# Six passes of small attention on eight cores: last quantised chunk scaled on VectorE, quantised keys masked on ScalarE, the first mask in four 32-row products, and a new order

## The chip, the cores and the metric

The kernel runs on the 8 cores of one Trainium2 chip. Each core holds 2 of the 16 batches and all of the weights; the cores don't exchange anything. The metric is the device time in microseconds of the slowest core.

## What is computed

Sequences of 128 tokens by 256 features, 16 heads of 16 features, go through eight steps: a cross attention with a mask over the batch (RMS norms), one with weights as a mask (layer norm behind it), two quantised attentions (self, then cross), a gated feed-forward, a cross attention, a self attention with a pair mask, and a feed-forward. The quantised attention, which the change touches most:

```python
def _fq(x, delta, zp, n_bits):
    xi = _round_ste(x / delta) + zp
    xq = jnp.clip(xi, 0.0, 2.0 ** n_bits - 1.0)
    return (xq - zp) * delta
...
sim = jnp.einsum('bhid,bhjd->bhij', _fq(q, dq, 128.0, 8), _fq(k, dk, 128.0, 8)) * SCALE
attn = jax.nn.softmax(sim, axis=-1)
out = jnp.einsum('bhij,bhjd->bhid', _fq(attn, dw, 0.0, 8), _fq(v, dv, 128.0, 8))
```

and in the first attention `scores = jnp.where(context_mask[:, None, None, :], scores, -jnp.inf)` ahead of the softmax.

## The kernel before, in words

The eight steps are passes 0 to 7 (`PASSES`): attentions in 0 to 3, 5 and 6, feed-forwards in 4 (gated) and 7. The quantised ones are passes 2 and 3. The two batches of a core, 0 and 1, go through the same steps as two chains, and each engine takes steps of both in turn. Each chain has four PSUM banks; a chunk `c` of four heads has bank `c` of its batch.

All engines walk one list, `ORDER`, which `make_order` (L272) makes from a table of words, `SCHEDULE` (L209): `1exp0` is the next step `exp`, chunk 0, of batch 1. An engine does those steps for which it has a function, in the order of the table, and each step waits on the semaphores of what it reads. So the table sets every engine's queue, and a step whose input is late holds up everything behind it on its engine.

An attention's steps: PE multiplies for keys, queries and values (`k`, `q`, `v`: L590, L620). Keys are spread over pairs of heads by a 0/1 column (`keep_keys`, `k_keep`, L1000: DVE), so that a score product of 32 rows (L676) gives two heads; four such products on four row strips fill four banks. In a pass with a mask, a 128-row product of the identity and the mask's row (`mask`, L645, product at L659) first puts the bias into each bank. Then, by chunk: `max` on DVE (L1072), `clamp` (L1081, L1083), four exponentials on ACT (`exp`: L863, with sums L860 in the quantised passes), the transposes on PE (`flip`, L691), their way back to SBUF (`evac`, `first`: L1110 to L1115, L870), the product with the values (`values`: L706, L711). Behind them come `lift`, `back`, `share`, `attend` (float passes) or `average` (quantised), the output projection `out` (L736), `sum` (L1154) and the statistics of the next norm, whose power is on POOL (L1212), then `norm` (z, L1044), `turn` (L634) and hT in two halves, one on ACT (L836) and one on DVE (L1055).

In the quantised passes ACT rounds keys, values and queries to int8 (`k_int` L826, `v_int` L831, `q_int` L843). After a chunk's exponentials DVE inverts the sums (L1089), makes the factor (`scale`, L1096), POOL multiplies the chunk of 512 columns by it (`weigh`, L1234), and DVE rounds (`round`, L1103) ahead of the transposes.

Where PE has nothing to do the table puts products of no use (`rest`, `stir`, `churn`, all L778, 28 in all: 3 at the start, 24 in passes 2 and 3, 1 at pass 7), each a 128x512 product into a free bank.

## Time and profile before

| what | value |
|---|---|
| median of 3 runs | 200.62 us (200.46 to 201.19) |
| the profiled execution | 201.83 us |
| its span on the slowest core (core 3) | 200.0 us |
| spans of the eight cores | 195.5 to 200.0 us |
| busy: PE, DVE, ACT, POOL | 166.2, 130.0, 110.0, 40.7 us |
| start of the first gates of pass 4, batch 0, core 3 | 113.19 us |

The span goes from the first to the last instruction of one core in one execution. Busy time of an engine is the sum of its instructions without overlaps. PE's clock is granted by a throttle; a share of 1.00 is 2.4 GHz, 0.50 is 1.2 GHz. What an idle engine waited for is taken from semaphore events.

### The profile page before, as it was taken

What the parts mean: (1) busy time and instruction counts of PE and PEld (TensorE: products, weight loads), DVE (VectorE), ACT (ScalarE), POOL (GpSimd) and SP (SyncE); (2) the same over time, 40 slices, a digit from 0 to 9 for tenths busy, and PEclk for the clock granted to TensorE, in tenths of its full rate; (3) what the DMA queues carried; (4) which work ended last, traced back from release to release, by engine and by line L of the source; (5) the groups of instructions that cost most, each with busy time, mean ns of one, the idle gap of its engine ahead of it and who ended that gap; (6) DMA issues with size and microseconds to landing.
All of it is one profiled execution on the core that took longest, in us unless ns stands there. A gap on an engine that the chain in (4) does not pass through costs nothing.

```text
span 200.0 us, 3749 instructions; the slowest of 8 cores (195.5 to 200.0 us)
## 1 busy us (share of the span) xinstructions
PE 166.2 (83%) x1357; PEld 123.8 (62%) x1357; DVE 130.0 (65%) x416; ACT 110.0 (55%) x378; POOL 40.7 (20%) x56
## 2 busy tenths in 40 slices
PE   2488999999977676599587899999978978889994
PEld 1174776855645373367245799898757647457993
DVE  4238796869976758989968855727558485653300
ACT  1402798149721478954878570049736675487340
POOL 4102000220021143660346440300030012010300
PEclk9999999999996979999979999999999999999999
DMA  5499999999500000000000000000000000000000
GB/s 109 91 245 239 301 333 351 285 343 309 205 0 0 2 0 3 2 0 3 0 0 0 7 0 0 0 3 0 3 2 0 3 0 0 0 5 0 0 29 26
DMA packets 5955, 14.49 MB, mean 72 GB/s; under 512 B 1072, under 2 KB 4144, under 8 KB 4912
## 3 DMA queue, kind: packets, MB, share of 16 engines
q1 hardware_dynamic: 5360, 14.11, 23.5%
q8 instruction: 11, 0.18, 0.3%
q10 hardware_dynamic: 576, 0.13, 0.3%
q14 instruction: 8, 0.07, 0.1%
HBM read 13.98 MB, written 0.26 MB: 71 GB/s over the span
## 4 chain that ended last, share of the span: by engine, by line
PE 58%; DVE 17%; ACT 13%; DMA 5%; issue 3%; SPq 1%; POOL 1%; DVEq 0%
PE ps L753 11%; PE ps L590 10%; ACT prob L863 9%; PE ps L768 7%; PE ps L691 5%; DMA prob<-in_ctx 5%; PE ps L736 5%; PE ps L676 4%; PE ps L620 4%; DVE neg_max_raw L1072 4%; PE ps L711 3%; PE ps L659 2%; PE ps L634 2%; PE ps L706 1%; DVE probT L1110 1%
## 5 line engine op out<-in xcount | busy, mean ns | idle before, releaser
L863 ACT ACTIVATE prob<-ps,neg_max 128x128 f32<-128x128 f32 x128 | 35.0, 421 | 1.3 <-DVE neg_max L1083 0.9
L1212 POOL TENSOR_TENSOR rstd<-var_eps,power 128x1 f32<-128x1 f32 x18 | 10.2, 565 | 111.1 <-DVE var_eps L992 88.5
L860 ACT ACTIVATE prob<-ps,neg_max,d_score 128x128 f32<-128x128 f32 x64 | 28.3, 479 | 4.3 <-DVE neg_max L1081 4.3
L1072 DVE TENSOR_REDUCE neg_max_raw<-ps 128x4 f32<-128x512 f32 x40 | 26.6, 683 | 5.4 <-PE ps L676 5.4
L753 PE MATMUL ps<-hT,w 128*128 128x128 f32 x192 | 23.3, 277 | 0.3 <-ACT hT L836 0.3
L753 PEld LDWEIGHTS ps<-hT,w 128*128 128x128 f32 x192 | 22.3, 192 | 1.5 <-issue 1.3
L691 PE MATMUL ps<-ident,prob 128*128 128x128 f32 x128 | 19.1, 281 | 2.3 <-ACT prob L863 2.2
L590 PE MATMUL ps<-hT,weights 128*128 128x128 f32 x128 | 20.7, 317 | 0.3 <-ACT hT L836 0.2
L1234 POOL TENSOR_TENSOR prob<-prob,prob_scale 128x512 f32<-128x512 f32 x16 | 17.5, 1092 | 16.2 <-DVE prob_scale L1096 16.1
L590 PEld LDWEIGHTS ps<-hT,weights 128*128 128x128 f32 x128 | 19.6, 229 | 1.9 <-issue 1.4
L836 ACT ACTIVATE hT<-ps,fvec 128x128 f32<-128x128 f32 x14 | 6.2, 445 | 25.5 <-PE ps L634 25.5
L691 PEld LDWEIGHTS ps<-ident,prob 128*128 128x128 f32 x128 | 13.8, 141 | 7.3 <-ACT prob L863 5.9
L768 PE MATMUL ps<-w,prob 128*128 128x256 f32 x64 | 14.8, 381 | 0.0
L860 ACT ACTIVATION_READ_ACCUMULATOR prob<-ps,neg_max,d_score 128x1 f32 x64 | 14.5, 227 | 0.0
L736 PE MATMUL ps<-weights,attT 128*128 128x256 f32 x48 | 12.9, 392 | 1.5 <-DVE attT L1146 0.8
L768 PEld LDWEIGHTS ps<-w,prob 128*128 128x128 f32 x64 | 11.7, 190 | 1.8 <-DVE prob L1182 0.5
L896 ACT ACTIVATE prob<-ps,fvec 128x128 f32<-128x128 f32 x32 | 9.0, 372 | 5.9 <-PE ps L753 5.9
L1228 POOL TENSOR_TENSOR x<-x,rvec 128x256 f32<-128x256 f32 x14 | 10.0, 724 | 11.0 <-PE ps L634 11.0
L711 PE MATMUL ps<-probT,v_float 128*32 128x128 f32 x256 | 10.9, 281 | 0.1
L1154 DVE TENSOR_TENSOR x<-ps,x 128x256 f32<-128x256 f32 x12 | 5.1, 422 | 8.5 <-PE ps L736 8.5
L736 PEld LDWEIGHTS ps<-weights,attT 128*128 128x128 f32 x48 | 8.2, 189 | 3.8 <-ACT attT L881 1.6
L676 PE MATMUL ps<-k_heads,qT 32*128 32x256 f32 x128 | 9.7, 406 | 0.5 <-issue 0.5
(118 smaller groups left out, 277.9 us busy)
## 6 DMA issues: line engine op xcount, KB each, us to landing
weights<-in_attention_weights SPq DMA_DIRECT2D x5, 1024.0 KB, 17.4
w<-in_L_xattn_ff_w SPq DMA_DIRECT2D x1, 2048.0 KB, 25.1
w<-in_L_xattn_w SPq DMA_DIRECT2D x2, 1024.0 KB, 16.8
rvec<-in_row_constants SPq DMA_DIRECT2D x1, 1664.0 KB, 12.7
weights<-in_attention_weights SPq DMA_DIRECT2D x4, 256.0 KB, 9.4
w<-in_L_xattn_ff_w SPq DMA_DIRECT2D x1, 1024.0 KB, 27.8
prob<-in_ctx SPq DMA_DIRECT2D x2, 128.0 KB, 6.7
x<-in_x SPq DMA_DIRECT2D x2, 128.0 KB, 6.8
```

The source lines that it names most:

```text
L590: last = pe.matmul(dst(mt), weights[:, a.index, which, kt, mt * P:(mt + 1) * P], src[:, kt, :], start=(kt == 0), stop=(kt == KT - 1))
L676: last = pe.matmul(bank(b, r)[:, kt * HC * S:(kt + 1) * HC * S], q[strip, kt, :], k_heads_of(a, b)[strip, kt, :, :], start=(a.mask is None ...
L691: last = pe.transpose(dst[:, j, :], src[:, c * CH + j, :], one[:, :])
L711: last = pe.matmul(pv(b, c // 2)[j * STRIP:(j + 1) * STRIP, c % 2 * S:(c % 2 + 1) * S], v_float[b][:, h, :], probT[b][:, slot, :], start=T ...
L736: last = pe.matmul(y_out(b), attT[b][:, kt, :], weights[:, a.index, 3, kt, :], start=(kt == 0), stop=(kt == KT - 1))
L753: last = pe.matmul(dst[:, j * S:(j + 1) * S], w1[f.index][:, kt, c0:c0 + P], hT[b][:, kt, :], start=(kt == 0), stop=(kt == KT - 1))
L768: last = pe.matmul(down_out(f, b), hidden[b][:, m, :], w2[f.index][:, m, :], start=(m == 0), stop=(m == MT - 1))
L860: last = act.activation(prob[b][:, h, :], src, ACT.Exp, bias=bias, scale=d_score[:, i:i + 1], accum_out=sums[b][:, h:h + 1])
L863: last = act.activation(prob[b][:, h, :], src, ACT.Exp, bias=bias)
L1072: dve.tensor_reduce(dst[b][:, hs], heads_of(chunk_bank(b, c)), AX_X, ALU.max, negate=True).then_inc(done[b], 1)
L1212: pool.tensor_tensor(rstd[b][:, :], var_eps[b][:, :], power[:, :], ALU.pow).then_inc(rstd_done[b], 1)
L1234: pool.tensor_tensor(prob[b][:, hs, :], prob[b][:, hs, :], prob_scale[b][:, hs].unsqueeze(2).broadcast_to([P, CH, S]), ALU.mult).then_inc( ...
```

## The change

1. **The last chunk** (3) of each quantised pass and batch has no `scale` on DVE and no `weigh` on POOL. One DVE instruction, `press`, multiplies the chunk by the inverse sums and by a per-partition constant `d_weigh`. Chunks 0 to 2 are as before.
2. **Quantised keys** are masked on ACT (`spread_keys`, `k_spread0`, `k_spread1`) instead of DVE: one instruction for each of the two columns of `head_rows`, 256 columns each, in place of one DVE product of 256 columns for each half.
3. **The first pass's mask** is one step, `mask0`: four products of 32 rows, whose left operand `strip_row` has ones in rows 0, 32, 64 and 96 and zeros elsewhere. It waits for keys, values and all queries.
4. **The order** is another table throughout. The products of no use are 24: 7 at the start, 14 in passes 2 and 3, 3 from pass 6 on.

```diff
+WEIGHED = (0, 1, 2)
...
-    names = ["k", "v"] + (["k_round", "v_round"] if p.quantised else []) + ["k_keep0", "k_keep1", "v_keep"]
+    names = ["k", "v"] + (["k_round", "v_round"] if p.quantised else []) + (["k_spread0", "k_spread1"] if p.quantised else ["k_keep0", "k_keep1"]) + ["v_keep"]
...
-0clear 1clear 0ctx_turn 0stats_ctx 0aggr_ctx 0square_ctx 0eps_ctx 0power_ctx 0restof0 0norm_keep 0stats_x 1restof0
...
+1clear 0clear 0ctx_turn 0stats_ctx 0aggr_ctx 0square_ctx 0restof0 0stats_x 1restof0 0norm_keep 0eps_ctx 0power_ctx
...
+                if a.mask == "batch":
+                    pe.wait_ge(consts_ready, 1)
+                    pe.wait_ge(k_ready[b], KT * (a.index + 1))
+                    values_out(a, b)
+                    pe.wait_ge(q_ready[b], KT * (a.index + 1))
+                    for r in range(STRIPS):
+                        strip = slice(r * STRIP, (r + 1) * STRIP)
+                        pe.matmul(chunk_bank(b, r), strip_row[strip, :], batch_bias[strip, b, :].unsqueeze(1).broadcast_to([STRIP, CH, S]),
+                                  start=True, stop=False, skip_group_check=True)
+                    return
...
+            def spread_keys(t, j, b):
+
+                a = PASSES[t]
+                act.wait_ge(k_rounded[b], QUANTISED.index(a.index) + 1)
+                act.activation(k_heads_of(a, b)[:, :, j, :], k_int[b][:, :].rearrange("p (t s) -> p t s", t=KT), ACT.Identity,
+                               scale=head_rows[:, j:j + 1]).then_inc(k_ready[b], 1)
...
+                dve.memset(strip_row[:, :], 0.0).then_inc(strip_cleared, 1)
+                dve.wait_ge(strip_cleared, 1)
+                for r in range(STRIPS):
+                    dve.memset(strip_row[r * STRIP:r * STRIP + 1, :], 1.0)
...
+                dve.tensor_scalar(d_weigh[:, :], d_inv[:, :].rearrange("p (i n) -> p i n", i=2)[:, :, 3], 0.0, None, ALU.max)
...
+            def press(t, c, b):
+
+                a = PASSES[t]
+                hs = heads_slice(c)
+                i = QUANTISED.index(a.index)
+                dve.wait_ge(inv_found[b], NC * i + c + 1)
+                dve.scalar_tensor_tensor(out=prob[b][:, hs, :], in0=prob[b][:, hs, :], scalar=d_weigh[:, i:i + 1],
+                                         in1=inv_sum[b][:, hs].unsqueeze(2).broadcast_to([P, CH, S]),
+                                         op0=ALU.mult, op1=ALU.mult).then_inc(pressed[b], 1)
```

ACT around batch 0's exponentials in pass 3 (the number at the end of a name is the batch; four of the `L860` are one chunk). Before:

```order
L843 ACTIVATE q_int_0<-ps,d_inv 128x256
L826 ACTIVATE k_int_1<-ps,d_inv 128x256
L860 ACTIVATE prob_0,sums_0<-ps,neg_max_0,d_score 128x128 x8
L831 ACTIVATE v_int_1<-ps,d_inv 128x256
L836 ACTIVATE hT_1<-ps,fvec 128x128
L860 ACTIVATE prob_0,sums_0<-ps,neg_max_0,d_score 128x128 x4
L843 ACTIVATE q_int_1<-ps,d_inv 128x256
L860 ACTIVATE prob_0,sums_0<-ps,neg_max_0,d_score 128x128 x4
```

and in the changed kernel (L878 are the exponentials, L837 `k_int`, L843 the masked keys):

```order
L878 ACTIVATE prob_0,sums_0<-ps,neg_max_0,d_score 128x128 x8
L837 ACTIVATE k_int_1<-ps,d_inv 128x256
L843 ACTIVATE k_heads_1<-k_int_1,head_rows 128x2x128
L878 ACTIVATE prob_0,sums_0<-ps,neg_max_0,d_score 128x128 x8
L854 ACTIVATE hT_1<-ps,fvec 128x128
L849 ACTIVATE v_int_1<-ps,d_inv 128x256
L843 ACTIVATE k_heads_1<-k_int_1,head_rows 128x2x128
L861 ACTIVATE q_int_1<-ps,d_inv 128x256
```

`v_int`, hT and `q_int` of batch 1 have moved behind batch 0's fourth chunk; `k_int` of batch 1 has moved from before the first chunk to behind the second, with one of its key instructions.

DVE at batch 0's last chunk in pass 3. Before:

```order
L1089 RECIPROCAL inv_sum_0<-sums_0 128x4
L1081 TENSOR_SCALAR neg_max_1<-neg_max_raw_1,d_score 128x4
L1096 TENSOR_SCALAR prob_scale_0<-inv_sum_0,d_inv 128x4
L1103 TENSOR_SCALAR probT_0<-prob_0 128x512
L1072 TENSOR_REDUCE neg_max_raw_1<-ps 128x4 x2
L1103 TENSOR_SCALAR probT_0<-prob_0 128x512
```

and in the changed kernel (L1125 is `press`, L1136 the rounding, L1109 the inverse of the sums):

```order
L1109 RECIPROCAL inv_sum_0<-sums_0 128x4
L1125 SCALAR_TENSOR_TENSOR prob_0<-prob_0,d_weigh,inv_sum_0 128x512
L1136 TENSOR_SCALAR probT_0<-prob_0 128x512 x2
L1084 CAST qT_q_1<-q_int_1 128x256
L1143 TENSOR_SCALAR probT_0<-ps 128x512 x2
```

The factor of the last chunk is gone, `press` stands directly behind its inverse and ahead of two roundings, and batch 1's maxima are no longer between them.

PE between pass 5 and pass 6. Before:

```order
L736 MATMUL ps<-weights,attT_0 128x256 x2
L590 MATMUL ps<-hT_1,weights 128x128 x4
L676 MATMUL ps<-k_heads_1,qT_1 128x256 x8
L634 MATMUL ps<-ident,z_0 128x128 x2
L620 MATMUL ps<-weights,hT_0 128x256 x2
L590 MATMUL ps<-hT_0,weights 128x128 x4
L691 MATMUL ps<-ident,prob_1 128x128 x4
```

and in the changed kernel (L687 scores, L738 and L747 the way out, L702 transposes, L722 values, L637 turn, L623 and L593 projections):

```order
L687 MATMUL ps<-k_heads_1,qT_1 128x256 x8
L738 MATMUL ps<-ident,att_0 128x128 x2
L747 MATMUL ps<-weights,attT_0 128x256 x2
L702 MATMUL ps<-ident,prob_1 128x128 x4
L789 MATMUL ps<-stirred 128x512
L702 MATMUL ps<-ident,prob_1 128x128 x4
L722 MATMUL ps<-probT_1,v_float_1 32x128 x4
L702 MATMUL ps<-ident,prob_1 128x128 x8
L722 MATMUL ps<-probT_1,v_float_1 32x128 x12
L637 MATMUL ps<-ident,z_0 128x128 x2
L731 MATMUL ps<-ident,heads_out_1 128x128 x4
L623 MATMUL ps<-weights,hT_0 128x256 x2
```

Batch 0's turn and projections for pass 6 have moved from before batch 1's transposes to behind them.

## Rows read from the trace of the kernel before

**Rows 1.** The page: busy time and instructions, then granted TensorE clock of 40 slices in tenths.
```profile
PE 166.2 (83%) x1357; PEld 123.8 (62%) x1357; DVE 130.0 (65%) x416; ACT 110.0 (55%) x378; POOL 40.7 (20%) x56
...
PEclk9999999999996979999979999999999999999999
```

**Rows 2.** Spans of the cores and their mean granted clock.
```profile
core 3: 200.0 us, clock 0.974
...
core 6: 195.5 us, clock 0.983
```

**Rows 3.** Stretches: us, busy us of each engine (instructions), granted clock, DMA share, GB/s.
```profile
55.00:113.00 58.00, 42.44 (x309) 28.93 (x308) 45.58 (x156) 35.37 (x140) 21.88 (x25) 0.91 0.00 1
113.00:145.00 32.00, 31.78 (x278) 28.31 (x278) 18.75 (x56) 16.65 (x51) 5.42 (x8) 1.00 0.01 2
145.00:182.00 37.00, 31.07 (x292) 21.64 (x292) 24.28 (x68) 22.60 (x74) 4.63 (x8) 1.00 0.01 1
```

**Rows 4.** First and last of three 4 us stretches with a low granted clock.
```profile
62.00:66.00 4.00, 4.00 (x18) 3.64 (x19) 1.35 (x5) 0.86 (x2) 0.08 (x1) 0.58 0.00 0
...
99.00:103.00 4.00, 3.60 (x23) 2.28 (x22) 2.23 (x12) 3.69 (x17) 1.56 (x2) 0.57 0.00 0
```

**Rows 5.** Chain that ended last: start, us, what; pass 0.
```profile
17.04 0.82 PE ps L659 x3
...
34.35 1.09 PE ps L736 x4
```

**Rows 6.** The same chain between passes 1 and 2.
```profile
59.97 0.42 DVE x L1154
60.40 0.32 DVE z L1044
```

**Rows 7.** Groups by line and form: count, busy us, mean ns, idle before.
```profile
L1234 POOL TENSOR_TENSOR prob<-prob,prob_scale 128x512 f32<-128x512 f32 x16 | 17.5, 1092 | 16.2 <-DVE prob_scale L1096 16.1
...
L778 PE MATMUL ps<-stirred 128*128 128x512 bf16 x28 | 9.5, 417 | 0.6 <-ACT prob L860 0.6
...
L691 PE MATMUL ps<-ident_b,probT 128*128 128x128 bf16 x64 | 6.4, 227 | 2.8 <-DVE probT L1103 2.8
...
L1112 DVE TENSOR_TENSOR probT<-ps,mask_weightT 128x512 f32<-128x512 f32 x8 | 5.2, 681 | 0.2 <-PE ps L691 0.2
...
L1015 DVE TENSOR_TENSOR k_heads<-k_int,head_rows 128x256 bf16<-128x256 int8 x8 | 3.1, 417 | 1.3 <-ACT k_int L826 1.1
...
L1159 DVE SCALAR_TENSOR_TENSOR gained<-x,moments,rvec 128x256 f32<-128x256 f32 x2 | 1.0, 476 | 0.0
```

**Rows 8.** ACT in order of time, pass 2, batch 1: start, us, idle before.
```profile
72.38 0.47 ACT L831 ACTIVATE v_int<-ps,d_inv 128x256 int8<-128x256 f32 x1 [1.28 <-PE ps L620]
...
75.79 0.47 ACT L843 ACTIVATE q_int<-ps,d_inv 128x256 int8<-128x256 f32 x1 [0.81 <-PE ps L590]
```

**Rows 9.** ACT in order of time, pass 3.
```profile
93.72 0.47 ACT L826 ACTIVATE k_int<-ps,d_inv 128x256 int8<-128x256 f32 x1 [2.35 <-PE ps L590]
...
97.57 0.51 ACT L831 ACTIVATE v_int<-ps,d_inv 128x256 int8<-128x256 f32 x1
...
99.09 0.45 ACT L860 ACTIVATE prob<-ps,neg_max,d_score 128x128 f32<-128x128 f32 x1
...
101.26 0.47 ACT L843 ACTIVATE q_int<-ps,d_inv 128x256 int8<-128x256 f32 x1 [0.31 <-PE ps L590]
```

**Rows 10.** DVE in order of time, last chunk of batch 0 in pass 3.
```profile
104.31 0.23 DVE L1096 TENSOR_SCALAR prob_scale<-inv_sum,d_inv 128x4 f32<-128x4 f32 x1
...
105.98 0.42 DVE L1103 TENSOR_SCALAR probT<-prob 128x512 bf16<-128x512 f32 x1
```

**Rows 11.** DVE in order of time, pass 3, batch 1.
```profile
96.97 1.23 DVE L1044 TENSOR_SCALAR z<-x,moments,rstd 128x256 f32<-128x256 f32 x1
```

**Rows 12.** PE in order of time, projections of batch 0 in pass 6.
```profile
151.86 1.10 PE L620 MATMUL ps<-weights,hT 128*128 128x256 f32 x4 [0.72 <-DVE hT L1055]
152.80 1.05 PE L590 MATMUL ps<-hT,weights 128*128 128x128 f32 x8
```

More of the change, by code:

```diff
@@ L157, in softmax_and_values @@
               "flip1 max3 clamp3 values0 evac1 exp3 flip2 values1 evac2 flip3 values2 evac3 values3").split()
-    left_out = [] if p.mask else ["mask", "clamp"]
-    stages = [stage for stage in stages if stage.rstrip("0123") not in left_out]
+    left_out = {None: ["mask0", "mask1", "mask2", "mask3", "clamp0", "clamp1", "clamp2", "clamp3"], "batch": ["mask1", "mask2", "mask3"]}.get(p.mask, [])
+    stages = [stage for stage in stages if stage not in left_out]
     return [stage.replace("evac", "first") if stage.startswith("evac") and p.taken_by_act(int(stage[-1])) else stage for stage in stages]
@@ L164, in round_of_statistics @@
     return [step + kind for step in ["stats_", "aggr_"] + (["square_"] if rms else []) + ["eps_", "power_"]]
-NUMBERED = ["mask", "score", "max", "clamp", "exp", "invert", "scale", "weigh", "round", "flip", "first", "evac", "values", "q", "q_keep", "k_keep", "gate",
+NUMBERED = ["mask", "score", "max", "clamp", "exp", "invert", "scale", "weigh", "press", "round", "flip", "first", "evac", "values", "q", "q_keep", "k_keep", "k_spread", "gate",
             "denom", "inv_denom", "lift", "back", "share", "up", "gelu", "mix", "down"]
@@ L348, in build @@
         d_out = sb("d_out", [P, 2], F32)
+        d_weigh = sb("d_weigh", [P, 2], F32)
         batch_mask = sb("batch_mask", [P, B * S], U8)
@@ L357, in build @@
         power = sb("power", [P, 1], F32)
+        strip_row = sb("strip_row", [P, P], BF16)
         stirred = sb("stirred", [P, 512], BF16)
@@ L647, in mask @@
                 a = PASSES[t]
+                if a.mask == "batch":
[8 more added lines that the diff above has]
+                    return
                 if c in (0, 2):
                     pe.wait_ge(q_ready[b], KT * a.index + c // 2 + 1)
-                if c == MASKS[0] and t == 0:
-                    pe.wait_ge(consts_ready, 1)
-                if c == MASKS[0] and a.mask != "batch":
+                if c == MASKS[0]:
                     pe.wait_ge(late_consts_ready, 1)
@@ L657, in mask @@
                     values_out(a, b)
-                bias = {"batch": batch_bias[:, b, :], "weights": weight_bias[:, :], "pairs": pair_bias[:, :]}[a.mask]
+                bias = {"weights": weight_bias[:, :], "pairs": pair_bias[:, :]}[a.mask]
                 pe.matmul(chunk_bank(b, c), ident_b[:, :], bias.unsqueeze(1).broadcast_to([P, CH, S]), start=True, stop=False, skip_group_check=True)
@@ L898, in up @@
                         last.then_inc(done, 1)
-            steps = {"ctx_keep": keep_context, "norm_keep": keep_normed, "k_round": round_keys, "v_round": round_values, "act_take": turn, "q_keep": queries,
+            steps = {"ctx_keep": keep_context, "norm_keep": keep_normed, "k_round": round_keys, "k_spread": spread_keys, "v_round": round_values, "act_take": turn, "q_keep": queries,
                      "exp": score, "first": evac, "lift": lift, "att_keep": attend, "gelu": up}
@@ L1005, in keep_keys @@
                     dve.wait_ge(head_rows_loaded, 16)
-                if a.quantised:
-                    dve.wait_ge(k_rounded[b], QUANTISED.index(a.index) + 1)
-                else:
-                    dve.wait_ge(k_mm[b], a.index + 1)
-                src = (k_int[b] if a.quantised else k_out(b))[:, kt * S:(kt + 1) * S].unsqueeze(1).broadcast_to([P, HC, S])
+                dve.wait_ge(k_mm[b], a.index + 1)
+                src = k_out(b)[:, kt * S:(kt + 1) * S].unsqueeze(1).broadcast_to([P, HC, S])
                 dst = k_heads_of(a, b)[:, kt, :, :]
@@ L1198, in _ @@
                      "k_keep": keep_keys, "v_keep": keep_values, "norm": norm, "dve_take": take, "q_widen": queries, "max": score, "clamp": clamp,
-                     "invert": invert, "scale": scale, "round": flip, "evac": evac, "denom": add_guard, "inv_denom": invert_denom, "share": share,
+                     "invert": invert, "scale": scale, "press": press, "round": flip, "evac": evac, "denom": add_guard, "inv_denom": invert_denom, "share": share,
                      "average": average, "sum": project_out, "gain": gain, "post": post_norm, "mix": up, "ff_sum": down}
```

127 lines of the change are left out of this document (65 added, 62 removed).

## The prediction

> **What bounds the kernel now.** I read the page first. TensorE (PE) is busy for 166.2 us of the 200.0, far ahead of VectorE (DVE, 130.0) and ScalarE (ACT, 110.0), and its granted clock is full except in slices 13 to 21 [rows 1]. A mean over stages with different limits proves little, so the second view is the busy time by stretch [rows 3]. From 55 to 113 us, the two quantised passes (2 and 3), PE is busy for 42.4 us of 58 and DVE for 45.6: no engine is full, and the end is set by one batch's row of steps, each waiting for the last. From 113 to 145 us PE is busy 31.8 of 32: it alone is the bound. From 145 to 182 us it idles 5.9 us. The third view is the chain that ended last, with the timeline beside it where the chain names a wait. What makes batch 0 reach 113 us earlier is worth its full time at the end, less what the PE-bound rest gives back.
>
> The cores differ by 4.5 us at the same instructions [rows 2], and the slowest sets the time. Core 3 has three stretches of low clock, of which the first and the last stand in [rows 4]: granted shares of 0.58 and 0.57 over 4 us, a mix of the two levels 1.2 and 2.4 GHz. Each costs PE work that is ready 4 x 0.42 = 1.7 us at most.
>
> The profiled execution took 201.83 us, 1.2 us above the median of 200.62. I make the sum as a difference against that execution and lay the difference on the median.
>
> **The change, part by part.** Batches are 0 and 1.
>
> *First pass's mask.* Four 128-row products of 512 columns become four of 32 rows on four row strips, for each batch. Before, three of them stood on the chain for 0.82 us [rows 5], 0.27 each. If the strips run side by side, four cost about 0.27, if not about 1.1: between 0.8 saved and nothing, for each batch. I take 0.6, since the scores are already issued in that strip form. The new wait is stricter: the one step waits for keys, values and both halves of the queries, and what is queued behind it on PE (scores) needed those anyway. But the output projection of batch 0, at 34.35 us on the chain [rows 5], lies behind ACT's steps: in the new order its `att_keep` stands behind all four exponentials of batch 1. So most of the 0.6 and of the earlier start is lost there: **-0.3**, bounds -1.5 and +1.5. The five new memsets and `d_weigh` are on DVE ahead of the first loads and in the late constants; I cost them at nothing, and 0.3 us if that cover is thin.
>
> *Between passes 1 and 2.* On the chain the normalisation of batch 0 (z) starts only when x of batch 1 has been added, which takes 0.42 [rows 6]. The new DVE order has z and `dve_take` ahead of that sum: **-0.4**. The price is that batch 1's output projection now stands on PE behind batch 0's turn; batch 1 has slack there.
>
> *Keys masked on ACT.* Eight DVE products of 417 ns go [rows 7], eight ACT instructions of 256 columns come. The nearest row is `k_int`, the same columns on ACT, 0.47 us [rows 9]. Two stand ahead of batch 0's third and fourth chunk of exponentials in pass 2 and one in pass 3: +0.96 and +0.48. The 3.3 us that DVE loses is worth nothing by itself; it is in the waits below.
>
> *ACT's order in pass 2.* `v_int` of batch 1 made ACT idle for 1.28 us ahead of batch 0's second chunk, as it was queued before PE had the product [rows 8]. In the new order batch 1's turn is taken before the first chunk, so PE has a chunk's time. The 0.81 us ahead of `q_int` I leave, as it falls in a stretch of low clock. -1.28 + 0.96 = **-0.3**.
>
> *ACT's order in pass 3.* Between batch 0's second and third chunk stood `v_int` and hT of batch 1, from 97.57 to 99.09; ahead of the fourth stood `q_int`, an idle 0.31 and a run of 0.47, some 0.7 net [rows 9]. These 2.2 us go, `k_int` (0.47) and one key instruction (0.48) come: **-1.2**. `k_int` of batch 1 also stood directly before the first chunk at 93.72 and is moved: **-0.5**.
>
> *Chunk 3 on DVE.* Before: scale on DVE at 104.31, the product on POOL, rounding at 105.98, so 1.67 us [rows 10]. Now one DVE instruction with two operands in SBUF, 512 columns. Bounds: 0.68 (two operands, one from PSUM, 512 columns) and 1.09 (POOL's own) [rows 7]; the 256-column form with both in SBUF takes 0.48, so I stay near the lower, 0.75. That saves 0.9 in each quantised pass on batch 0's path; I take 0.8, as DVE has other work queued between: **-1.6** for the two.
>
> One row speaks against it. A DVE z took 1.23 us at 96.97 instead of 0.4, and a POOL product of a chunk ran at that time [rows 11]: the two engines hold each other up. The Trainium skill, "SBUF — State Buffer", section "SBUF: two separate sides", says that VectorE with two SBUF inputs, or in a two-port mode, and GpSimd exclude each other for a whole instruction. By that rule each new product that meets a POOL product of the other batch would wait for up to a whole one. The order puts it where POOL has little queued, so up to 1.1 us on one of the four, which I keep as a bound.
>
> *Sum for the start of the gates:* -0.3 - 0.4 - 0.3 - 1.2 - 0.5 - 1.6 = -4.3 us.
>
> **What is handed back.** Two groups of four transposes of batch 1 in pass 3 used to run before the gates and now run among them: 16 such groups take 6.4 us [rows 7], so **+0.8**. And batch 0's projections of pass 6 (1.10 us and twice about 1.05 [rows 12]), which filled PE while ACT made batch 1's exponentials of pass 5, now come after them. Those 3 us of filler move to where batch 0's own exponentials need cover. Between nothing and +2.9; I take the middle, **+1.5**.
>
> Difference: -4.3 + 2.3 = -2.0 us, 199.8 for an execution like the profiled one, **198.6 us** at the median. Less than 0.5% (1.0 us) can't be told from no change here.
>
> **Rivals.**
> *The lead is kept, 196.3.* The fillers do as much good where they stand now and the clock holds: 200.62 - 4.3. For it: from 113 us on PE's work is the same. Against: PE idles 5.9 us in 145 to 182 already.
> *It is given back, 200.4, no change.* PE is full from 113 to 145 us, and batch 1, whose pass 3 now begins after batch 0's values, ends last. If all of 2.9 + 0.8 is handed back and batch 1 stays 0.4 behind, -4.3 + 4.1 = -0.2.
> *The clock, 202.0, slower.* The products of no use that keep PE busy (L778, 28 in all, each 417 ns of PE [rows 7]) go down to 24; in passes 2 and 3 from 24 to 14. The first low stretch [rows 4] comes right behind the wait of [rows 6], and taking ten of the fillers out leaves PE idle for longer in such places. Two more low stretches on the slowest core, in the projections, cost 2 x 1.7 = 3.4 over my forecast. It decides from two more; with one more it is 200.3. The Trainium skill, "TensorE: Matmul & The Clock Gate", section "Part 1: The HAM clock gate", says that the throttled state is the default and activity releases it, which is this mechanism; the trace agrees so far as the share is 0.58 in [rows 4] and 1.00 where PE is full in [rows 3]. For it: 0.91 already in 55 to 113 us. Against: the removed waits shorten the gaps.
> *ACT or batch 1 becomes the bound, 201.9, slower.* 3.8 us more on ACT, whose exponentials of batch 1 follow without a gap in pass 2, and the later start of batch 1 in pass 0 (+1.5) with a product on DVE that waits for POOL (+1.1): 198.6 + 3.3.
> That the strips don't run side by side is a case within my forecast: +0.6 for each batch, mostly hidden.
>
> **Chances.** Forecast (197 to 199.6) 0.41, lead kept 0.16, given back 0.20, clock 0.15, ACT or batch 1 0.08. Faster by over 0.5%: 0.57; within: 0.20; slower: 0.23. The range of 195.4 to 202.2 takes in the kept lead with 0.9 us of the first pass's bound, and the clock case; the forecast's own range is 197.0 to 199.8.
>
> **What would show it.** Right: exponentials of batch 0 in pass 3 run as two blocks with under 1.1 us between them; the new DVE product takes 0.7 to 0.8 us; the first gates start 3 to 5 us earlier on cores with like clocks; PE then is full for over 30 us and idles more around pass 5 than before. The mask's four products span some 0.3 us. Wrong: ACT waits in pass 2 for batch 1's products as before, the new product takes over 1 us or waits for POOL, the granted clock of 55 to 113 us falls under 0.88 on the slowest core, or the output projection of batch 0 in pass 0 begins after 36 us.

## The result: 3.1% slower, and the profile after

The changed kernel took 205.97, 207.48, 214.30 and 218.22 us; the kernel before, beside it, 199.99 to 201.19. In the two longest executions two cores ran at a mean clock of 0.85 to 0.88, and the ratio leaves them out: **1.031**, with a 95% interval of 1.022 to 1.039. The forecast was 198.6 us with a range of 195.4 to 202.2, so the time is outside it and on the other side.

The page of the profiled execution (205.97 us, span 204.1 on core 4), as in [rows 1]:

```profile
PE 168.2 (82%) x1345; PEld 127.8 (63%) x1353; DVE 131.2 (64%) x414; ACT 113.8 (56%) x386; POOL 35.9 (18%) x52
...
PEclk9999999999999858596696999999999999999999
```

Spans and mean granted clocks, as in [rows 2]:

```profile
core 0: 201.9 us, clock 0.924
...
core 4: 204.1 us, clock 0.941
...
core 6: 194.7 us, clock 0.965
```

Stretches of core 4, to be held against [rows 3]: us, busy us of PE, PE's weight loads, DVE, ACT and POOL, granted clock.

```profile
55.00:113.00 58.00, 42.36 (x293) 30.59 (x298) 41.93 (x134) 34.03 (x128) 15.10 (x18) 0.79 0.00 1
113.00:145.00 32.00, 29.66 (x241) 26.46 (x241) 21.50 (x65) 18.18 (x63) 7.01 (x9) 1.00 0.01 1
145.00:182.00 37.00, 34.04 (x317) 24.08 (x316) 25.49 (x69) 25.02 (x82) 3.79 (x6) 1.00 0.01 2
```

The same view of core 0, the passes as a whole and their longest low piece:

```profile
55.00:113.00 58.00, 45.11 (x268) 32.23 (x264) 39.76 (x129) 34.45 (x130) 14.88 (x18) 0.74 0.00 1
...
88.00:102.00 14.00, 12.30 (x65) 8.75 (x66) 8.75 (x28) 9.43 (x37) 2.87 (x3) 0.51 0.01 1
```

In passes 2 and 3 the granted clock fell from 0.91 to 0.79 on the slowest cores. The last row shows why a busy share is no comfort here: PE is busy for 12.30 of 14 us, and does so at a share of 0.51, which is 1.2 GHz nearly throughout.

**Where the 4.1 us between the two spans are.** These are the spans of the two profiled executions, 201.83 and 205.97 us; the ratio stands for 6.2 us, as the other execution that it counts took 207.48 and the median before is 200.54. Each core's way can be cut at instructions of PE. The table has the slowest core of before (3) and that of after (4), in us:

| stretch, batch 0 | before | after | difference |
|---|---|---|---|
| first keys begin (weights have come) | 10.90 | 11.07 | +0.2 |
| first keys to first score of pass 0 | 6.89 | 8.21 | +1.3 |
| to the output projection of pass 0 | 16.55 | 15.92 | -0.6 |
| to that of pass 1 | 19.77 | 20.92 | +1.2 |
| to the first gates | 59.08 | 60.92 | +1.8 |
| to the end of PE | 84.16 | 84.11 | 0.0 |
| behind PE | 2.69 | 2.98 | +0.3 |

The third, fourth and sixth row are the same on all eight cores within some 0.2 us, and the first depends on when a core's weights come. The second has two values after the change: 8.15 to 8.35 on cores 3, 4 and 7, 5.3 to 6.1 on the others; before it was 6.05 to 7.65. The fifth, from the output projection of pass 1 to the first gates, is called the **way to the gates** from here on. It runs from 57.5 (core 6) to 63.4 (core 0). For it I use one more number, the **low time**: the granted clock in slices of 1 us from 40 to 130, each counted as (1 - share)/0.5, added up over a core. Mean of the eight cores (least to most):

| | low time | way to the gates at a low time |
|---|---|---|
| before | 7.7 (3.4 to 10.2) | 55.6 at 3.4; 57.3 to 57.7 at 6.8; 58.3 to 59.1 at 10.2 |
| after | 23.5 (13.6 to 30.7) | 57.5 at 13.6; 59.8 to 60.9 at 20.5 to 23.9; 63.3 and 63.4 at 30.7 |

From core 6 to core 0 the changed kernel pays 5.9 us for 17.1 us of low time, 0.35 for each. On this way its order is the quicker one at equal low time (57.5 at 13.6, where before has 58.3 to 59.1 at 10.2), but it has three times as much low time. PE's waits did not get longer for it: the longest one on this way is 1.8 to 1.9 us on every core after the change, and 1.9 to 2.9 us before.

### The profile page after: what moved, and what is told of

The parts are those of the page before. It is cut to its first block, busy times and chain, and to the rows that moved or that the text cites. A ratio compares the mean times of both kernels' runs of the same rounds, so it can differ in the third digit from the quotient of the medians.

```text
span 204.1 us, 3737 instructions; the slowest of 8 cores (194.7 to 204.1 us)
## 1 busy us (share of the span) xinstructions
PE 168.2 (82%) x1345; PEld 127.8 (63%) x1353; DVE 131.2 (64%) x414; ACT 113.8 (56%) x386; POOL 35.9 (18%) x52
## 4 chain that ended last, share of the span: by engine, by line
PE 56%; DVE 19%; ACT 13%; DMA 5%; issue 3%; POOL 2%; SPq 0%; DVEq 0%
PE ps L593 12%; PE ps L764 11%; ACT prob L881 8%; PE ps L779 7%; DVE neg_max_raw L1092 5%; PE ps L747 5%; DMA weights<-in_attention_weights 5%; PE ps L687 4%; PE ps L623 4%; PE ps L702 3%; PE ps L717 3%; PE ps L637 2%; DVE z L1064 2%; POOL rstd L1245 2%; PE ps L722 2%
## 5 line engine op out<-in xcount | busy, mean ns | idle before, releaser
L878 ACT ACTIVATE prob<-ps,neg_max,d_score 128x128 f32<-128x128 f32 x64 | 28.3, 465 | 6.8 <-DVE neg_max L1101 6.7
L1245 POOL TENSOR_TENSOR rstd<-var_eps,power 128x1 f32<-128x1 f32 x18 | 10.2, 565 | 110.7 <-DVE var_eps L1015 84.0
L764 PE MATMUL ps<-hT,w 128*128 128x128 f32 x192 | 22.7, 277 | 0.8 <-ACT hT L854 0.6
L593 PE MATMUL ps<-hT,weights 128*128 128x128 f32 x128 | 20.5, 317 | 2.3 <-ACT hT L854 2.3
L593 PEld LDWEIGHTS ps<-hT,weights 128*128 128x128 f32 x128 | 18.9, 226 | 4.6 <-issue 4.3
L702 PE MATMUL ps<-ident,prob 128*128 128x128 f32 x128 | 19.4, 280 | 1.3 <-ACT prob L881 1.1
L702 PEld LDWEIGHTS ps<-ident,prob 128*128 128x128 f32 x128 | 14.0, 140 | 5.7 <-ACT prob L881 4.2
L1267 POOL TENSOR_TENSOR prob<-prob,prob_scale 128x512 f32<-128x512 f32 x12 | 12.7, 1058 | 23.9 <-DVE prob_scale L1116 23.9
L747 PE MATMUL ps<-weights,attT 128*128 128x256 f32 x48 | 13.3, 400 | 2.9 <-DVE attT L1179 1.4
L878 ACT ACTIVATION_READ_ACCUMULATOR prob<-ps,neg_max,d_score 128x1 f32 x64 | 13.6, 212 | 0.0
L722 PE MATMUL ps<-probT,v_float 128*32 128x128 f32 x256 | 11.1, 280 | 2.2 <-DVE probT L1148 1.2
L747 PEld LDWEIGHTS ps<-weights,attT 128*128 128x128 f32 x48 | 8.2, 189 | 5.7 <-DVE attT L1179 2.1
L637 PE MATMUL ps<-ident,z 128*128 128x128 f32 x28 | 6.2, 306 | 5.4 <-DVE z L1064 4.0
```

The costliest lines, as they stand in the source:

```text
L593: last = pe.matmul(dst(mt), weights[:, a.index, which, kt, mt * P:(mt + 1) * P], src[:, kt, :], start=(kt == 0), stop=(kt == KT - 1))
L637: last = pe.transpose(turned_norm(b, kt), src[:, kt * P:(kt + 1) * P], ident[:, :])
L702: last = pe.transpose(dst[:, j, :], src[:, c * CH + j, :], one[:, :])
L722: last = pe.matmul(pv(b, c // 2)[j * STRIP:(j + 1) * STRIP, c % 2 * S:(c % 2 + 1) * S], v_float[b][:, h, :], probT[b][:, slot, :], start=T ...
L747: last = pe.matmul(y_out(b), attT[b][:, kt, :], weights[:, a.index, 3, kt, :], start=(kt == 0), stop=(kt == KT - 1))
L764: last = pe.matmul(dst[:, j * S:(j + 1) * S], w1[f.index][:, kt, c0:c0 + P], hT[b][:, kt, :], start=(kt == 0), stop=(kt == KT - 1))
```

## The experiments

Each ratio is the time of a run over that of the kernel before on the same chip, with its 95% interval in brackets. "m_split", and the runs made from it, mix the tables of the two kernels. The theory **clock** says that too few products of no use, in other places, cost the granted clock. Its rivals are the new order itself, or one of the three edits.

**1. The products of no use.** a_warm_double is the changed kernel with each of its 14 in passes 2 and 3 issued twice.

```diff
-0weigh1 1score0 1score1 0flip0 1max0 0churn1of2 0churn1of2
+0weigh1 1score0 1score1 0flip0 1max0 0churn1of2 0churn1of2 0churn1of2 0churn1of2
```

> The changed kernel with each of its 14 products of no use in passes 2 and 3 issued twice (28), nothing else. Theory clock (too few of these products, so TensorE falls to the low level in 4 to 9 stretches for each core instead of 1 to 3): low stretches go back to 1 to 3 for each core, granted clock of the cores back to 0.97 to 0.98, time 196 to 200 us, ratio to the kernel before 0.98 to 1.00. Theory order (the new order has longer waits itself, and the clock only follows): ratio stays 1.02 to 1.04. Theory of the edits (press, keys on ScalarE): also stays above 1.02.

Measured is 1.003 (0.999 to 1.007), so 2.8% of the 3.1 are gone. The low time is 1.7 us on the mean core, which is less than the 7.7 before the change, and four cores had none. The mean way to the gates falls from 60.9 to 54.7 us, 0.28 us for each us of low time. Core 7 in passes 2 and 3:

```profile
55.00:113.00 58.00, 42.39 (x348) 29.69 (x349) 47.37 (x149) 38.71 (x150) 18.07 (x22) 1.00 0.00 1
```

b_warm_14 is the kernel before with ten of its 24 taken out (one of the first `churn0of2`, two `churn2of2`, and of pass 3 three `churn0of3`, `churn1of3`, two `churn2of3`, `churn3of3`).

> The kernel before with 10 of its 24 products of no use in passes 2 and 3 taken out, so 14 as in the changed kernel, 2 of them in pass 3 as there; nothing else. Theory clock: low stretches rise from 1 to 3 for each core to 4 or more, granted clock 0.93 to 0.96, time 204 to 208 us, ratio 1.02 to 1.04. Theory order or edits: the number of these products matters little here, ratio 0.995 to 1.01.

The ratio is 1.017 (1.009 to 1.025) and the low time 20.9 us. Core 1 from 82 us on (in the same stretch it had 0.94 before):

```profile
82.00:113.00 31.00, 24.00 (x161) 17.06 (x161) 23.39 (x80) 20.27 (x85) 12.93 (x13) 0.67 0.00 1
```

So ten products of no use are worth some 3.4 us (1.7%). More of them in the new table and fewer in the old one both move the granted clock and the time, each the way that the theory says. a_warm_placed put 15 more into the longest waits instead of doubling:

```diff
+1restof2 1restof2      ahead of 0score0 of pass 2
+0churn0of2 x3          ahead of 1score0 of pass 2
+0churn1of3 0churn1of3  ahead of 0flip1 of pass 3
...
```

> The changed kernel with 15 more products of no use in passes 2 and 3 (29), put into the waits of TensorE over 0.5 us that the trace of the changed kernel shows (ahead of both batches' scores in pass 2, ahead of transposes of chunk 1 and 2, ahead of the turns into pass 3). Theory clock: at least as good as doubling in place, granted clock 0.97 to 0.99, time 194.5 to 199 us, ratio 0.97 to 0.99. Theory order or edits: above 1.02.

Its nine executions took 200.12 to 204.31 us and give no ratio, so there is no verdict. In the profiled one the low time is 6.0 us, against 1.7 with the doubling, so placing them by the length of the waits did no better.

a_first and a_second double seven each, ahead of and behind batch 0's output projection of pass 2.

> The changed kernel with the seven products of no use ahead of batch 0's output projection of pass 2 issued twice (21 in all); the seven behind it once. Theory clock, by place: low stretches between 57 and 82 us go from 2 to 3 for each core to about 1, those between 84 and 102 us stay (1 to 4); output projection of pass 1 to gates 57 to 60 us; ratio 1.01 to 1.02. If the place does not matter: as a_second.

> The changed kernel with the seven products of no use behind batch 0's output projection of pass 2 (batch 1's in pass 2, and the two of pass 3) issued twice (21 in all); the seven ahead of it once. Theory clock, by place: low stretches between 84 and 102 us, which were the longest (8 to 12 us in one piece), go; those at 57 to 82 stay; output projection of pass 1 to gates 55.5 to 58 us; ratio 1.005 to 1.015, better than a_first.

a_first has 1.013 (1.009 to 1.016) and a_second 1.022 (1.016 to 1.027), so my guess that the second half matters more was wrong. With the first seven doubled the low time behind 82 us falls too, from 13.9 to 8.5 us; with the last seven it falls to 7.2, but that ahead of 82 us stays (10.3, where the changed kernel has 9.6). b_more gave the kernel before nine more:

```diff
-1gain 1post 0q0 0k_round 0v_keep 1stats_next 0k_keep0 0stirof2
+1gain 1post 0q0 0k_round 0v_keep 1stats_next 0k_keep0 0stirof2 0restof2
...
```

> The kernel before with nine more products of no use in passes 2 and 3 (33): those that stood alone or in pairs issued twice. If the kernel before still loses by its clock: 0 or 1 low stretches for each core, output projection of pass 1 to gates 55.5 to 56.5 us, ratio 0.988 to 0.995. If they only lengthen TensorE's queue: ratio 1.000 to 1.008.

The ratio is 1.001 (0.996 to 1.006). All eight cores keep 6.8 us of low time and 57.4 to 57.8 us to the gates, as before. These nine, at these places, take no low time away: more is not better by itself.

**2. The edits in the old order.** b_edits has all three, with the 24 products of before.

```diff
-1q0 0clamp2 0clamp3 1k_round 0round0 1q_keep0 0invert1 1k_keep0 0exp2 1k_keep1
+1q0 0clamp2 0clamp3 1k_round 0round0 1q_keep0 0invert1 1k_spread0 0exp2 1k_spread1
...
-0invert3 1clamp1 1clamp2 0scale3 0round2 1max3 0weigh3 0flip2
+0invert3 1clamp1 1clamp2 0press3 0round2 1max3 0flip2
```

> All three edits (last chunk on VectorE, quantised keys on ScalarE, first mask in four 32-row products) in the order of the kernel before, with its 24 products of no use: only the names change places that the edits need. Theory clock: granted clock as before, and the edits alone give between -1.6 (press 2 x -0.8) +1.4 (keys) -0.3 = -0.5 us and +1: ratio 0.99 to 1.005. Theory of the edits: ratio 1.015 or more.

The ratio is 1.018 (1.013 to 1.022), which I did not expect. All eight cores need 61.1 to 61.3 us to the gates, at a low time of 10.2 us on five of them; that is some 2.5 more than before at the same low time. Part of the ratio lies elsewhere: behind the gates cores 0 to 2 need 85.7 to 86.3 us instead of 84.2, and on core 1 the granted share is 0.82 from 187 to 200 us. In pass 2 PE waits for the second key instruction, which stands behind a chunk of exponentials on ACT (core 3, PE in order of time, idle before in brackets):

```profile
73.49 0.54 PE L688 MATMUL ps<-k_heads,qT_q 32*128 32x256 bf16 x8 [3.21 <-ACT k_heads L844]
```

The edits alone, each in the old order:

> The kernel before with the quantised keys masked on ScalarE, each of the two instructions at the place in the order where the VectorE product stood; nothing else. Theory (the second key instruction of batch 1 stands behind batch 0's third chunk of exponentials, 1.8 us, so batch 1's scores come late, and VectorE waits for them ahead of batch 0's next step): output projection of pass 1 to gates 60.5 to 62 us on all cores instead of 55.6 to 59.1, ratio 1.015 to 1.025. My price of it in the prediction (0.96 + 0.48 us on ScalarE, nothing else): 1.4 us, ratio 1.003 to 1.010.

> The kernel before with the last quantised chunk scaled by one VectorE instruction in place of the factor, and nothing on POOL for it; keys, mask and order as before. My price of press (0.8 in each quantised pass): from the output projection of batch 0 in pass 1 to its gates 1.6 us less than before at the same number of low stretches, ratio 0.990 to 0.997. Rival (VectorE held while POOL multiplies): press takes 1.2 us or more where a POOL product runs, ratio 1.000 to 1.005. Rival (this edit is what costs the 1.75% that all three cost in this order): ratio 1.01 or more.

> The kernel before with the first pass's mask as one step of four 32-row products at the place of the last of the four old ones, with its memsets; nothing else. Strips side by side: the four products span 0.4 us as in the changed kernel, first keys to first score 0.5 to 0.7 us less than before, first score to output projection 16.8 instead of 16.55, ratio 0.997 to 1.002. Rival (the memsets and the stricter wait delay the start): ratio 1.003 to 1.01.

b_keys has 1.012 (1.003 to 1.022) and 58.6 to 58.9 us to the gates at a low time of 6.8, where before has 57.3 to 57.7: +1.3. b_press has 1.019 (1.011 to 1.027) and again 58.8 to 58.9 at 6.8: **+1.3 where I had -1.6**. Together they make the 2.5 of b_edits, while the three ratios add up to more than its 1.018: at this width the ratios don't divide the loss, and the ways do. b_mask has 1.002 (0.998 to 1.007). Its way from the first keys to the first score is 5.7 to 6.85 us instead of 6.05 to 7.65, and that from the score to the output projection 17.13 to 17.15 instead of 16.55, so nothing is left of the gain.

Why press costs in the old order stands in DVE's rows of pass 2. The kernel before, core 4 (the factor, the rounding of the third chunk, that of the last), and b_press, core 1 (press, the same two roundings):

```profile
78.41 0.22 DVE L1096 TENSOR_SCALAR prob_scale<-inv_sum,d_inv 128x4 f32<-128x4 f32 x1
78.54 0.42 DVE L1103 TENSOR_SCALAR probT<-prob 128x512 bf16<-128x512 f32 x1
...
80.14 0.42 DVE L1103 TENSOR_SCALAR probT<-prob 128x512 bf16<-128x512 f32 x1
```

```profile
78.01 0.74 DVE L1109 SCALAR_TENSOR_TENSOR prob<-prob,d_weigh,inv_sum 128x512 f32<-128x512 f32 x1
78.68 0.42 DVE L1120 TENSOR_SCALAR probT<-prob 128x512 bf16<-128x512 f32 x1
...
80.28 0.42 DVE L1120 TENSOR_SCALAR probT<-prob 128x512 bf16<-128x512 f32 x1
```

The price of press is what I took, 0.74 to 0.75, on batch 0; one of the four, the last of batch 1, takes 1.05 to 1.07 us on every core. But the rounding behind it is that of the **third** chunk, which before waited for a factor of 0.22 and now for 0.74. The last rounding stands behind the same work as before, so it comes 2.27 us behind the start of press, where it came 1.73 behind that of the factor. The time on POOL that I took off lay beside this rounding and the maximum, on another engine. That makes 0.54 in each of the two passes, 1.1 of the 1.3.

**3. Start and pass 1.** m_split takes the table of b_edits up to `0out` of pass 1, and from there that of a_warm_double; s_single the same with the 14 once.

> All three edits; the order of the kernel before up to the output projection of batch 0 in pass 1, and from there the changed kernel's order with its 14 products of no use in passes 2 and 3 issued twice. Theory (the changed kernel lost by its clock in passes 2 and 3 and by a start that runs the first projections at the low level where the weights come late; its order in passes 2 and 3 itself is good): first keys to first score 5.7 to 6.8 us on every core, then 16.8 and 19.8 to the output projections of pass 0 and 1, then 54.4 to 55.5 to the gates, then 84.3: slowest core 193.5 to 196 us, time 195 to 199, ratio 0.975 to 0.99. Theory order (the new order in passes 2 and 3 is the loss): ratio above 1.0.

> m_split with its 14 products of no use in passes 2 and 3 issued once, as in the changed kernel: start and pass 1 as before the change, all else as the changed kernel. Theory clock: granted clock 0.94 to 0.955, output projection of pass 1 to gates 58 to 62 us, ratio 1.015 to 1.025, so 2% over m_split. Rival (start and pass 1 carry the loss): ratio under 1.005.

m_split has 0.998 (0.994 to 1.002), where I had expected 0.975 to 0.99, and s_single 1.019 (1.011 to 1.027) with a low time of 25.2 us. The clock loss is there with the old start as well. Start and pass 1 are worth 0.5% beside it by a_warm_double against m_split, and 1.2% by the changed kernel against s_single. What happens at the start is in PE's rows. After the change, core 4, where the weights come late, then the first line of core 6 and of core 7, where they come early:

```profile
11.07 2.08 PE L593 MATMUL ps<-normed_ctxT,weights 128*128 128x128 f32 x8 [3.56 <-DMA weights<-in_attention_weights]
12.94 0.63 PE L637 MATMUL ps<-ident,z 128*128 128x128 f32 x2
14.12 2.04 PE L593 MATMUL ps<-hT,weights 128*128 128x128 f32 x8 [0.55 <-ACT hT L854]
15.96 1.91 PE L623 MATMUL ps<-weights,normed_ctxT 128*128 128x256 f32 x4
```

```profile
7.93 1.13 PE L593 MATMUL ps<-normed_ctxT,weights 128*128 128x128 f32 x8
```

```profile
8.37 2.01 PE L593 MATMUL ps<-normed_ctxT,weights 128*128 128x128 f32 x8
```

The same eight products take 2.08 us on core 4 and 1.13 on core 6, so PE runs at the low level on core 4. The wait for the weights is not needed for that: on core 7 PE has no idle time ahead of its keys, they take 2.01 us and the queries 2.04, and its way to the first score is 8.15 us. Before the change the keys take 1.91 to 2.08 us on all eight cores, early or late. What decides the level at the start stays open. The turn, which before ran ahead of the keys (inside the wait, where there is one), now stands behind them. a_turn moves it back:

```diff
-1restof0 0power_x 0restof0 0restof0 0ctx_keep 0norm 0k 0consts 0dve_take 0turn
+1restof0 0power_x 0restof0 0restof0 0ctx_keep 0norm 0turn 0k 0consts 0dve_take
```

> The changed kernel with one step moved: batch 0's turn of pass 0 on TensorE ahead of its keys, as before the change, so that it runs in the wait for the first weights. Theory start (on cores whose weights come late, keys, queries and values all run at the low level behind that wait, and the turn and its way through ScalarE and VectorE stand in the chain): first keys to first score on late cores 7.0 us instead of 8.2, on early ones 5.3 to 6.1 as now; ratio 1.02 to 1.028 instead of 1.031. Rival (the start does not set the slowest core): ratio unchanged within 0.3%.

The ratio is 1.014 (1.008 to 1.019), better than expected. Two cores with late weights went from keys to score in 6.0 and 6.6 us, a third in 9.7, as PE waited 2.40 us more for the weights of its queries; the others took 4.7 to 5.4. The 1.7% (3.4 us) are more than the 1.6 to 2.2 us on those two explain. In its profiled execution the low time is 19.6 us instead of 23.5, which at 0.28 each would be 1.1 us more, and the two ratios come from different chips; the rest stays open.

**4. Press and keys in the new order.** s_weigh, s_keys and s_both take m_split and put back the chunk on POOL, the keys on DVE, or both:

```diff
-0invert3 0round2 0values1 0k 0press3 0flip2
+0invert3 0round2 0values1 0k 0scale3 0weigh3 0flip2
...
-1v_keep 1k_spread0 1q_widen 1k_spread1
+1v_keep 1k_keep0 1q_widen 1k_keep1
```

> m_split with the last quantised chunk back on POOL (factor on VectorE, product on POOL, as before the change), in place of press. If press is worth what the prediction gave it in the new order (0.8 for each quantised pass): output projection of pass 1 to gates 1.6 us longer than m_split at the same number of low stretches (55.9 without one), ratio to the kernel before 1.004 to 1.010. If the product on POOL lay beside other work of VectorE (as b_press says of the old order, where press cost 1.2 us): within 0.5 us of m_split or faster, ratio 0.990 to 1.000.

> m_split with the quantised keys back on VectorE, one product for each half, at the places in the order where the ScalarE instructions stood. If the key instructions on ScalarE stand beside its waits in the new order: within 0.5 us of m_split, ratio 0.995 to 1.002. If they cost ScalarE 0.5 us for each as in the prediction (0.96 + 0.48): 1 to 1.4 us faster to the gates, ratio 0.990 to 0.994. If VectorE is the fuller one: slower by 0.8 us or more.

> m_split with both taken back, chunk on POOL and keys on VectorE: of the change only the order in passes 2 to 7 (with doubled products of no use) and the mask in strips are left. Theory (the gain of m_split is in the order, and press and keys on ScalarE give nothing by themselves): ratio 0.990 to 1.000, the output projection of pass 1 to gates 53.5 to 54.8 us without a low stretch. Rival (the edits carry the gain): 1.004 or more.

They have 0.996 (0.992 to 1.000), 0.994 (0.991 to 0.998) and 0.998 (0.994 to 1.001), and m_split 0.998: in the time of the kernel no difference between the four is shown. The cores tell more, though by one core each: with no low time m_split needs 54.27 us to the gates and s_weigh 55.15, so press is worth **0.9** in the new order (0.5 in pass 2, where the table now has the third chunk's rounding ahead of it, and 0.4 in pass 3). With a low time of 3.4, s_keys needs 54.6 to 55.3 and m_split 54.9 to 55.6: ScalarE's keys cost some 0.3.

**5. Where the rest of the 4.0 us went.** Without the mask my sum for the start of the gates was -4.0. At full clock the way to the gates is 54.36 us (a_warm_double, four cores) against 55.66 in the old order (b_mask, core 0): 1.3, not 4.0. One reason stands in DVE's and POOL's rows of the changed kernel at batch 0's z, core 4:

```profile
90.16 1.12 DVE L1064 TENSOR_SCALAR z<-x,moments,rstd 128x256 f32<-128x256 f32 x1 [0.31 <-POOL rstd L1245]
```

```profile
89.57 0.55 POOL L1245 TENSOR_TENSOR rstd<-var_eps,power 128x1 f32<-128x1 f32 x1 [0.41 <-DVE var_eps L1015]
90.09 1.04 POOL L1267 TENSOR_TENSOR prob<-prob,prob_scale 128x512 f32<-128x512 f32 x1
```

The factor of batch 1's chunk is made while POOL works out the power that z waits for, so z and the product start together, on every core. Before only batch 1's z met one [rows 11]; now both do, at 1.12 and 1.18 us instead of 0.40. The Trainium skill, "SBUF — State Buffer", section "SBUF: two separate sides", has the shared port as a lock that one instruction holds to its end, against VectorE in a two-port mode or with two SBUF inputs. By that rule z can't end before the product; the trace agrees, since z ends 0.15 us behind it, but no row shows the mode of z. s_norm is s_keys, which has the keys on VectorE, with both z one place ahead:

```diff
-1churn1of2 1churn1of2 1scale2 0norm 0k_round 1evac0 1weigh2
+1churn1of2 1churn1of2 0norm 1scale2 0k_round 1evac0 1weigh2
...
-0churn2of3 0churn2of3 0scale2 1norm 0evac0 0weigh2 1turn
+0churn2of3 0churn2of3 1norm 0scale2 0evac0 0weigh2 1turn
```

> s_keys with two steps moved: each z of passes 2 to 3 (batch 0's and batch 1's) one place ahead, in front of the factor of the other batch's third chunk, so that POOL's product of that chunk starts behind z and not together with it. Theory (VectorE and POOL hold each other up): both z take 0.40 us instead of 1.12 and 1.18, output projection of pass 1 to gates 0.7 us shorter than s_keys at the same low time (53.8 instead of 54.6 with one stretch), ratio 0.988 to 0.993. Rival (z is long for a reason of its own, or the delayed POOL product takes the time back): z stays over 1 us, or the way to the gates stays at 54.6 to 55.3; ratio 0.992 to 0.997.

The ratio is **0.989 (0.982 to 0.996)**, the lowest here, though its interval overlaps with that of s_keys (0.991 to 0.998). It lies 1.1% under the kernel before. Core 2, DVE and then POOL, at batch 0's z:

```profile
84.17 0.41 DVE L1068 TENSOR_SCALAR z<-x,moments,rstd 128x256 f32<-128x256 f32 x1 [0.58 <-POOL rstd L1249]
84.50 0.22 DVE L1120 TENSOR_SCALAR prob_scale<-inv_sum,d_inv 128x4 f32<-128x4 f32 x1
...
84.97 1.16 DVE L1039 TENSOR_TENSOR k_heads<-k_int,head_rows 128x256 bf16<-128x256 int8 x1
86.05 0.40 DVE L1079 TENSOR_SCALAR hT<-ps,fvec 128x128 f32<-128x128 f32 x1
```

```profile
84.81 1.04 POOL L1271 TENSOR_TENSOR prob<-prob,prob_scale 128x512 f32<-128x512 f32 x1 [0.67 <-DVE prob_scale L1120]
```

Both z take 0.41 us on all eight cores, and the way to the gates is 53.57 us without low time. m_split needs 54.27, but has the keys on ScalarE. What the move itself gives is read from pass 3 at full clock, 22.73 us in s_keys and 22.27 in s_norm: 0.5.

It comes from batch 1's z, behind which batch 0's last inverse and press are queued: press starts 18.7 us behind the output projection of pass 2 instead of 19.2. At batch 0's z the collision has only moved: POOL's product now meets the key product of DVE, which takes 1.16 us instead of 0.41, and DVE's half of hT stands behind it. Batch 0's first scores of pass 3 come 7.77 us behind the output projection of pass 2 on all eight cores, where s_keys, with that z at 1.12, has 7.60.

One further theory fell. In pass 3 of a_warm_double the exponentials of batch 0 end 1.0 us earlier than before the change, counted from the output projection of pass 2 (17.15 against 18.1), and yet the next projection comes at 22.70 against 22.74. I held that batch 1's queries, queued ahead on PE, were the cause. s_last moves them behind:

```diff
-1turn 0evac1 1act_take 1dve_take 1v_round 0invert3 1q0 ... 0press3 0round2 0values0 0values1 1q_keep0 0round3 0flip2 1q_widen 0flip3
+1turn 0evac1 0values0 0values1 0invert3 0press3 0round2 0round3 0flip2 0flip3 1act_take 1dve_take 1v_round ...
...
-0values3 1score0 0average 1score1 1max0 0out 1clamp0 1exp0
+0values3 0average 0out 1q0 1q_keep0 0sum 0stats_next 1q_widen ... 1score0 ... 0norm 1max0 1clamp0 1exp0
```

> s_norm with batch 0 put first at the end of pass 3: its inverse, press, two roundings, transposes, values and output projection stand ahead of batch 1's queries (TensorE), its half of hT (VectorE) and its scores. Theory (batch 1's steps hold up batch 0 there): output projection of pass 2 to that of pass 3 falls from 22.27 us to 21.2 to 21.8 on batch 0. Batch 1 starts pass 3 some 2.5 us later, in a stretch where TensorE is full: gates to TensorE's end 84.3 if that is hidden, up to 86 if batch 1 then ends last; ratio 0.985 to 0.997. Rival (the exponentials, not batch 1's steps, set the end of pass 3): 22.2 us or more as now, ratio 0.990 to 1.000.

The ratio is 1.017 (1.010 to 1.024). Pass 3 took 22.09 us where s_norm has 22.27, so the queries were not the cause. What stays ahead of the last inverse on DVE is batch 1's z with its wait for the power and two ways back; that this is the rest was not tried. The loss came from my own edit. Core 3, ACT:

```profile
107.14 0.46 ACT L879 ACTIVATE prob<-ps,neg_max,d_score 128x128 f32<-128x128 f32 x1 [3.38 <-DVE neg_max L1105]
...
108.91 0.47 ACT L855 ACTIVATE hT<-ps,fvec 128x128 f32<-128x128 f32 x1
```

Batch 0's half of hT for the gates stands behind batch 1's first exponentials, which now come late: 8.3 to 9.9 us from the projection to the gates on all eight cores, instead of the 4.74 of the kernel before and of m_split and s_norm.

## Why the prediction was wrong, by its steps

*What bounds the kernel.* This was right in form: from the gates to PE's end both kernels take the same time (84.2 and 84.1 to 84.3 us), and what is won or lost before them is won or lost at the end.

*The clock.* This is the step that failed. The sum for the forecast has no term for it, so ten products of no use fewer in passes 2 and 3 stood there at nothing. The mechanism was named as a rival with 0.15, and its two signs were counted (24 products to 14; 0.91 in 55 to 113 us), but it was sized as **two more** low stretches of 1.7 us each, 3.4 together. Measured are 15.8 us more of low time on the mean core. Doubling the products gives back 0.28 us for each of them, and s_single against m_split gives the same (61.5 and 55.4 us to the gates at a low time of 25.2 and 3.8). By that the clock costs 4.4 us; by the 0.35 between the changed kernel's own cores it would be 5.5. a_warm_double brings 2.8% of the 3.1 back. I took the removed waits to be a point against it. The longest waits did get shorter, 1.8 to 1.9 us instead of 1.9 to 2.9, and that did not replace the missing products. The Trainium skill, "TensorE: Matmul & The Clock Gate", section "Part 1: The HAM clock gate", has the throttled state as the default, from which activity releases the engine. The trace agrees: nothing else than products of no use was taken away in b_warm_14, and the share of core 1 from 82 to 113 us is 0.67 there instead of 0.94.

*The start.* It was left out. The new table has the turn behind the keys, and a step that is moved out of a wait should have been priced: it is part of the 1.3 us on the slowest core. The mask itself (-0.3) is worth nothing (b_mask); its four products span 0.40 us on core 4, side by side as taken. From the first score to the output projection of pass 0 the new order wins 0.6 us. Pass 1 is 1.15 us longer in it on every core, which I had at nothing; why was not traced.

*Pass 2 at full clock.* The terms -0.4, -0.3 and -0.8 make -1.5, and 28.17 fell to 26.91 us, -1.3. The sum holds; of its terms only press was measured by itself, and it gave 0.5 instead of 0.8.

*Pass 3 at full clock.* The terms -1.2, -0.5 and -0.8 make -2.5, and 22.74 fell to 22.71 us, which is nothing. The exponentials do run as two blocks, 0.9 us apart in a_warm_double and 1.1 on core 4 of the changed kernel:

```profile
99.46 0.46 ACT L878 ACTIVATE prob<-ps,neg_max,d_score 128x128 f32<-128x128 f32 x1
99.81 0.20 ACT L878 ACTIVATION_READ_ACCUMULATOR prob<-ps,neg_max,d_score 128x1 f32 x1
100.10 0.47 ACT L837 ACTIVATE k_int<-ps,d_inv 128x256 int8<-128x256 f32 x1
100.60 0.51 ACT L843 ACTIVATE k_heads<-k_int,head_rows 128x256 bf16<-128x256 int8 x1
101.02 0.44 ACT L878 ACTIVATE prob<-ps,neg_max,d_score 128x128 f32<-128x128 f32 x1
```

Their end came 1.0 us earlier, not 1.7 (both without low time). The turn into pass 3 was 0.6 us later because of z, and press gave 0.4. The rest went on DVE behind the exponentials, of which batch 1's z took the 0.5 that s_norm gives back; the remainder is open. That z and a POOL product hold each other up was in the text, but I looked for it at press, which took 0.74 to 0.75 us on every core of the changed kernel, and not at z, whose row I had shown.

*Press.* It takes the 0.75 us that I had, but gave -0.9 for both passes in the new order instead of -1.6, and +1.3 in the old one. I had the factor, POOL's product and the rounding as one row of steps, where the third chunk's rounding and a maximum of DVE filled the time of POOL's product anyway.

*Handed back.* The forecast was +2.3 us. Measured on the mean core are +0.1 from the gates to PE's end and +0.2 behind it. The gates of core 4 start at 117.04 us, and PE is busy for 29.07 of the next 30 us, nearly the full stretch that the text had. In 149 to 186 us it idles 3.1, where the text had it idling more than the 5.9 of before.

*One rival's sum.* The time for ACT or batch 1 as the bound adds 3.3 us to the forecast, while the two terms named with a price beside the 3.8 us of ACT are 1.5 and 1.1, 2.6 together; the step from there to 3.3 isn't in the text.

## What to carry over

Before filler work is taken out or moved, price the clock: count the granted share in slices and measure what a microsecond at the low level costs (here 0.28 to 0.35). In this kernel ten products fewer of 128x512 took the low time from 7.7 to 20.9 us. An edit has no price apart from its place in the queues: press was worth -0.9 us in one order and +1.3 in another, and the keys on ScalarE cost 0.3 in one and 1.3 in the other. When two engines hold each other up, look where the collision goes when one of the two is moved. When a step is taken off one engine, ask whose work stands directly behind its replacement.

## What was not expected of the hardware

The granted clock reads 1.00 in 11 to 19 us of core 4, while the eight products there take 2.04 to 2.08 us (1.13 on core 6): at the start the length of like products has to be read, not that column. Core 0 of the changed kernel stayed at a share of 0.51 for 14 us though PE was busy for 12.3 of them. And DVE's key product in s_norm took 1.16 us instead of 0.41 where it met POOL's next product, as z had before it.
